# The gathered table in three bf16 parts, and the one-hot as the stationary operand of the group sums

**Profile.** The page is one execution under the profiler, slowest core; times in us unless marked ns, Lnnn a source line. Parts: engine busy times, 40 slices in busy tenths (PEclk is TensorE's granted clock), DMA queues, the critical chain, the costliest instruction groups (busy, mean ns, idle before and its releaser), DMA issues.

```text
span 2844.9 us, 37481 instructions
## 1 busy us (share of the span) xinstructions
PE 1920.3 (67%) x10315; PEld 1728.4 (61%) x10315; DVE 1322.6 (46%) x4841; ACT 469.9 (17%) x965; POOL 1646.9 (58%) x1679
## 2 busy tenths in 40 slices
PE   0588888888888898999999644444444444444444
PEld 0578788778878888888989533333333333343333
DVE  2899756665666566556566422222222222222221
ACT  0133322322222323323333200000000000000000
POOL 1000055544545556555666777777777777777776
PEclk9976566665666666656676755555555555555555
DMA  1333344433434444444444211122222222222222
GB/s 41 100 102 106 98 133 115 121 110 107 119 112 115 128 125 132 129 121 128 133 142 126 75 53 53 53 53 53 53 71 68 68 68 71 68 68 70 70 67 63
DMA packets 175477, 262.06 MB, mean 92 GB/s; under 512 B 36979, under 2 KB 112879, under 8 KB 175177
## 3 DMA queue, kind: packets, MB, share of 16 engines
q1 hardware_dynamic: 120501, 149.86, 17.5%
q0 software_dynamic: 53248, 109.16, 14.5%
q10 hardware_dynamic: 1520, 0.59, 0.1%
HBM read 240.22 MB, written 19.25 MB: 91 GB/s over the span
## 4 chain that ended last, share of the span: by engine, by line
PE 25%; issue 15%; DVE 6%; DVEq 4%; DMA 0%; ACT 0%; SPq 0%; ACTq 0%
PE p_g L674 20%; DVEq L964 3%; DVE arena L955 3%; PE p_sum L646 2%; DVE acc L968 2%; DVE x L1128 1%; PE p_hT L731 0%; PE p_hT L751 0%; PE p_mT L751 0%; PE p_pre L705 0%; PE p_hT L732 0%; DVEq L968 0%; PE p_agg L706 0%; PE p_mT L717 0%; PE p_sum L648 0%
## 5 line engine op out<-in xcount | busy, mean ns | idle before, releaser
L494 POOL DMA_INDIRECT arena<-table,source x1664 | 1629.9, 980 | 880.2 <-issue 461.8
L674 PE MATMUL p_g<-arena 128*128 128x112 f32 x3328 | 901.5, 423 | 770.7 <-issue 365.1
L674 PEld LDWEIGHTS p_g<-arena 128*128 128x128 f32 x3328 | 733.7, 306 | 916.2 <-issue 520.9
L646 PE MATMUL p_sum<-hot,split 128*128 128x56 f32 x3324 | 647.9, 354 | 111.9 <-DVE split L917 72.3
L646 PEld LDWEIGHTS p_sum<-hot,split 128*128 128x128 f32 x3324 | 623.6, 283 | 123.4 <-issue 117.6
L968 DVE TENSOR_TENSOR acc<-p_g,acc 128x112 f32 x640 | 175.7, 275 | 1036.0 <-PE p_g L674 898.8
L955 DVE TENSOR_SCALAR arena<-iota,local 128x112 f32<-128x112 f32 x1664 | 364.4, 292 | 0.1
L917 DVE TENSOR_TENSOR split<-arena,split 128x768 fp32r<-128x768 f32 x277 | 261.6, 944 | 0.0
L524 ACT CAST split<-arena 128x768 fp32r<-128x768 f32 x277 | 227.3, 826 | 164.7 <-PE p_sum L648 84.7
L483 POOL MEMSET acc<- 128x7424 f32 x1 | 6.3, 6285 | 302.4 <-PE p_g L664 302.4
L912 DVE TENSOR_TENSOR hot<-local,iota 128x336 fp32r<-128x336 f32 x277 | 138.9, 501 | 0.2
(11 more groups left out here) (144 smaller groups left out, 1243.5 us busy)
## 6 DMA issues: line engine op xcount, KB each, us to landing
arena<-in_edge_attr_dram SPq DMA_DIRECT2D x276, 384.0 KB, 3.3
arena<-table,source POOLq DMA_INDIRECT x1664
work<-in_x_dram SPq DMA_DIRECT2D x96, 128.0 KB, 3.4
table<-h SPq DMA_DIRECT2D x49, 128.0 KB, 3.5
x_dram<-x SPq DMA_DIRECT2D x49, 128.0 KB, 3.4
work<-x_dram SPq DMA_DIRECT2D x49, 128.0 KB, 2.5
out_dram<-x SPq DMA_DIRECT2D x48, 128.0 KB, 2.2
work<-in_dst_dram SPq DMA_DIRECT2D x1, 828.0 KB
```

The source lines that it names most:

```text
L494: pool.indirect_dma_start(rows2[:, slot], None, table[0:bound], bass.IndirectOffsetOnAxis(ap=source2[:, col:col + 1], axis=0)).then_inc(s_ ...
L646: pe.matmul(o[:, 0:W], split[:, g % SPLIT, h, t], hot[:, g % SPLIT, t], start=(t == 0 and h == 0), stop=(t == T - 1 and h == 1))
L674: pe.matmul(p_g[u % 2][:, m * W2:(m + 1) * W2], rows2[:, n % ROWS2], hot2[:, n % HOT2], start=begins, stop=ends).then_inc(s_mm, 1)
```

**Old kernel.**

| what | value |
| --- | --- |
| device time, median of 3 runs (lowest to highest) | 2859.34 us (2847.63 to 2859.83) |
| the profiled execution: device time, span | 2846.74 us, 2844.9 us |
| busy: TensorE matmul, weight load | 1920.3 us (67%), 1728.4 us (61%) |
| busy: VectorE, ScalarE, GpSimd | 1322.6 us (46%), 469.9 us (17%), 1646.9 us (58%) |
| L494, indirect gathers: number, mean | 1664, 980 ns |
| L674, matmul records of the gather tiles: number, mean | 3328, 423 ns |
| L646, matmuls of the group sums: number, mean | 3324, 354 ns |
| L648, matmuls that count: number, mean | 1662, 215 ns |

**Reference program.**

```python
h = relu(layernorm(x))
agg = segment_sum(edge_attr, dst) / max(count(dst), 1)
m = prelu(layernorm(concat(h, agg) @ W1 + b1) * gamma + beta)
x = x + m @ W2 + b2
h = relu(layernorm(x))
deg = count(dst)
norm = rsqrt(deg[src]) * rsqrt(deg[dst])
out = x + segment_sum(h[src] * norm[:, None], dst)
```

**Change tried.** A node's row in the table becomes three bf16 parts of 128 values (768 bytes in place of 512) whose sum is the fp32 value. ScalarE and VectorE make the parts; a gather tile is three bf16 matmuls into one accumulator, and its one-hot matrix is bf16 too. In the group sums the operands change places: the one-hot matrix is stationary (56 columns), the split rows move, with two more columns, one of ones, that give the counts; ScalarE copies the result out of PSUM, and two transposes turn it (`turn_group`) before VectorE adds it to the ring, two steps later than before. The gather sums have one PSUM bank in place of two. The phases are cut otherwise, gathers begin at step 66 in place of 62, and a unit holds three chunks in the phases of one class. The waits that gained `past(...)` belong to a fallback for other inputs, which shares its semaphores now.

```diff
-LAG_ADD = 3
+LAG_ADD = 5
-LAG_STORE = 35
+LAG_STORE = 38
-PHASES = ((0,), (1,), (2, 3), (4, 5, 6, 7), (8, 9, 10, 11, 12))
+PHASES = ((0,), (1,), (2,), (3, 4, 5), (6, 7, 8, 9, 10, 11, 12))
-GATHER_AT = 62
+GATHER_AT = 66
...
-        step = 2 if len(classes) == 1 else 1
+        step = max(1, PACE // len(classes))
...
-    unit_done_at = [GATHER_AT + (end - 1) // PACE + 2 for _, end in units]
+    unit_done_at = [GATHER_AT + (end - 1) // PACE + 1 for _, end in units]
...
             def sums(g):
                 pe.wait_ge(s_hot, g + 1)
-                wait(pe, s_add, g - 1)
-                o = p_sum[g % 2]
                 pe.wait_ge(s_hi, g + 1)
                 pe.wait_ge(s_lo, g + 1)
+                wait(pe, s_fw, g - 1)
                 for t in range(T):
                     for h in range(2):
-                        pe.matmul(o[:, 0:W], split[:, g % SPLIT, h, t], hot[:, g % SPLIT, t], start=(t == 0 and h == 0), stop=(t == T - 1 and h == 1))
-                for t in range(T):
-                    last = pe.matmul(o[0:2, CNT_AT:CNT_AT + W], ones_r[:], hot[:, g % SPLIT, t], start=(t == 0), stop=(t == T - 1))
+                        last = pe.matmul(p_sum[g % 2][0:W, 0:SW], hot[:, g % SPLIT, t], split[:, g % SPLIT, h, t],
+                                         start=(t == 0 and h == 0), stop=(t == T - 1 and h == 1))
                 last.then_inc(s_sum, 1)
+
+            def turn_group(g):
+                pe.wait_ge(s_fw, g + 1)
+                wait(pe, s_add, g)
+                pe.transpose(p_win[:, 0:W], fw[:, g % FW, 0:P], ident[0:W, 0:W])
+                pe.transpose(p_win[0:2, CNT_AT:CNT_AT + W], fw[:, g % FW, P:SW], ident[0:W, 0:W]).then_inc(s_win, 1)
...
+            def copy_sums(g):
+                act.wait_ge(s_sum, g + 1)
+                wait(act, s_win, g - FW + 1)
+                act.copy(fw[:, g % FW], p_sum[g % 2][0:W, 0:SW]).then_inc(s_fw, 1)
...
-                wait(pe, s_unit, u - 1)
-                pe.matmul(p_g[u % 2][:, m * W2:(m + 1) * W2], rows2[:, n % ROWS2], hot2[:, n % HOT2], start=begins, stop=ends).then_inc(s_mm, 1)
+                wait(pe, s_unit, u)
+                for a in range(3):
+                    last = pe.matmul(p_g[:, m * W2:(m + 1) * W2], rows2[:, n % ROWS2, a], hot2[:, n % HOT2],
+                                     start=(begins and a == 0), stop=(ends and a == 2))
+                last.then_inc(s_mm, 1)
...
-                pool.indirect_dma_start(rows2[:, slot], None, table[0:bound],
+                pool.indirect_dma_start(rows2[:, slot].rearrange("p a h -> p (a h)"), None, table[0:bound],
...
-                dve.tensor_scalar(hot2[:, n % HOT2], iota[:], local2[:, col:col + 1], None, ALU.is_equal).then_inc(s_hot2, 1)
+                dve.tensor_scalar(hot2[:, n % HOT2], iota_b[:], local2[:, col:col + 1], None, ALU.is_equal).then_inc(s_hot2, 1)
...
                 for j in range(NT):
-                    last = act.activation(h2[:, s, j], x1[:, s, j], ACT.Relu, scale=scale2[:, j:j + 1], bias=nb[:, 2, j:j + 1])
-                last.then_inc(S["h2"], 1)
+                    act.activation(h2[:, j], x1[:, s, j], ACT.Relu, scale=scale2[:, j:j + 1], bias=nb[:, 2, j:j + 1])
+                    last = act.activation(h2_parts[:, s, j, 0], x1[:, s, j], ACT.Relu, scale=scale2[:, j:j + 1], bias=nb[:, 2, j:j + 1])
+                last.then_inc(S["h2f"], 1)
+
+            def h2_mid(S, i, s):
+                k = 2 * i + s
+                act.wait_ge(S["rest"], past(S, "rest") + k + 1)
+                act.copy(h2_parts[:, s, :, 1], rest[:]).then_inc(S["mid2"], 1)
...
+            def h2_rest(S, i, s):
+                k = 2 * i + s
+                dve.wait_ge(S["h2f"], past(S, "h2f") + k + 1)
+                wait(dve, S["h2"], k, past(S, "h2"))
+                dve.tensor_tensor(rest[:], h2[:], h2_parts[:, s, :, 0], ALU.subtract).then_inc(S["rest"], 1)
+
+            def h2_low(S, i, s):
+                k = 2 * i + s
+                dve.wait_ge(S["mid2"], past(S, "mid2") + k + 1)
+                dve.tensor_tensor(h2_parts[:, s, :, 2], rest[:], h2_parts[:, s, :, 1], ALU.subtract).then_inc(S["h2"], 1)
...
-    args.append(nc.dram_tensor("table", (padded, h), F32, kind="Internal").ap())
+    args.append(nc.dram_tensor("table", (padded, 3 * h), BF16, kind="Internal").ap())
```

More of the change, by code:

```diff
@@ L19 @@
 SPLIT = 4
+FW = 4
+SW = P + 2
 NT = 2
@@ L178, in gnn_kernel @@
         ones = sb("ones", [P, 2])
-        ones_r = sb("ones_r", [P, 2], F32R)
+        fw = sb("fw", [W, FW, SW])
+        iota_b = sb("iota_b", [P, W2], BF16)
+        ident_b = sb("ident_b", [P, P], BF16)
         ones_b = sb("ones_b", [P, P], BF16)
@@ L205, in gnn_kernel @@
         x1 = sb("x1", [P, 2, NT, P])
-        h2 = sb("h2", [P, 2, NT, P])
+        h2 = sb("h2", [P, NT, P])
+        rest = sb("rest", [P, NT, P])
+        h2_parts = sb("h2_parts", [P, 2, NT, 3, P], BF16)
         slow_dst = sb("slow_dst", [1, P], I32)
@@ L209, in gnn_kernel @@
         slow_rows = local2[:, 0:P]
-        cnt_row = local2[0:1, P:P + NODES]
-        sums_g = [local2[:, P + NODES * (u + 1):P + NODES * (u + 2)] for u in range(2)]
+        slow_parts = local2[:, 0:3 * P // 2].bitcast(BF16).rearrange("p (a h) -> p a h", a=3)
+        cnt_row = local2[0:1, 2 * P:2 * P + NODES]
+        sums_g = local2[:, 2 * P + NODES:2 * P + 2 * NODES]
         work = sb("work", [P, 38 * P])
@@ L229, in gnn_kernel @@
         p_sum = [bank(f"p_sum{i}") for i in range(2)]
-        p_g = [bank(f"p_g{i}") for i in range(2)]
+        p_win = bank("p_win")
+        p_g = bank("p_g")
         p_hT = bank("p_hT")
@@ L267, in gnn_kernel @@
         s_sum = sem("group_summed")
+        s_fw = sem("group_copied")
+        s_win = sem("group_turned")
         s_add = sem("group_added")
@@ L291, in result_sems @@
         def result_sems(tag):
-            S = {name: sem(f"{tag}_{name}") for name in ("moved", "turned", "added")}
+            S = {name: sem(f"{tag}_{name}") for name in ("turned", "added")}
             for name in ("x1_in", "stored"):
@@ L297, in gnn_kernel, with wait, past @@
         block = ctx.enter_context(nc.Block())
-        def wait(eng, s, value):
+        def wait(eng, s, value, more=0):
             if not isinstance(value, int) or value > 0:
-                eng.wait_ge(s, value)
+                eng.wait_ge(s, value + more)
+        def past(S, name, u=None):
+            if S is S1 or S is R1 or name == "moved":
+                return 0
+            if u is None:
+                return NK * (2 if name == "pn" else 1)
+            return 16 * (slot_steps(u) + (NT - 1 if u == (NK - 1) % 2 and name in ("xa_in", "xb_in", "stored") else 0))
         def steps(step_ops, half):
@@ L350, in gnn_kernel @@
         S1 = step_sems("n")
-        S2 = step_sems("g")
+        S2 = dict(S1)
         R1 = result_sems("r")
-        R2 = result_sems("rg")
+        R2 = dict(R1, moved=sem("result_moved"))
         @block.sync
@@ L523, in upper @@
                 wait(act, s_sum, g - SPLIT + 1)
-                act.copy(split[:, g % SPLIT, 0], rows[:, g % RING]).then_inc(s_hi, 1)
+                act.copy(split[:, g % SPLIT, 0, :, 0:P], rows[:, g % RING]).then_inc(s_hi, 1)
+            def copy_sums(g):
+                act.wait_ge(s_sum, g + 1)
+                wait(act, s_win, g - FW + 1)
+                act.copy(fw[:, g % FW], p_sum[g % 2][0:W, 0:SW]).then_inc(s_fw, 1)
             def x_sd(S, i, s):
                 k = 2 * i + s
-                act.wait_ge(S["var"], k + 1)
-                wait(act, S["rstd0"], k)
+                act.wait_ge(S["var"], past(S, "var") + k + 1)
+                wait(act, S["rstd0"], k, past(S, "rstd0"))
                 act.activation(sd[:, 0], mv[:, 0, :, 1], ACT.Sqrt, bias=eps[:, 0:1]).then_inc(S["sd"], 1)
@@ L534, in norm_x @@
                 k = 2 * i + s
-                act.wait_ge(S["nb"], k + 1)
-                wait(act, S["hTp"], k)
+                act.wait_ge(S["nb"], past(S, "nb") + k + 1)
+                wait(act, S["hTp"], k, past(S, "hTp"))
                 for j in range(NT):
@@ L542, in copy_hT @@
                 k = 2 * i + s
[L543 to L546, removed]
+                act.wait_ge(S["hTp"], past(S, "hTp") + k + 1)
+                wait(act, S["pre"], k, past(S, "pre"))
+                wait(act, S["some"], k, past(S, "some"))
+                wait(act, S["any"], k, past(S, "any"))
                 act.copy(hTc[:], p_hT[:, 0:NT * P + NT]).then_inc(S["hT"], 1)
@@ L550, in copy_pre @@
                 k = 2 * i + s
[L551 to L552 removed]
+                act.wait_ge(S["pre"], past(S, "pre") + k + 1)
+                wait(act, S["midc"], k, past(S, "midc"))
                 act.copy(pre, p_pre[:, :].rearrange("p (j f) -> p j f", j=NT)).then_inc(S["prec"], 1)
[L554 to L555 removed]
+                act.wait_ge(S["any"], past(S, "any") + k + 1)
+                wait(act, S["rstd1"], k, past(S, "rstd1"))
```

(118 more changed lines are left out.)

125 lines of the change are left out of this document (62 added, 63 removed).

**Outcome.** Run time went up by 0.73%.

The changed kernel takes 2874.94 us (median of six runs, 2869.72 to 2877.69) against 2853.1 us before on the same chips: the ratio is 1.0073, with a 95% interval of 1.0053 to 1.0093. It is a little slower, where 2630 us was forecast.

The account below looks back on a forecast made before the run. TensorE was taken to bound the steps with gathers (GpSimd next), and GpSimd's gathers the tail. Minus 230 us in the steps and plus 15 us in the tail gave about 2635 us; predicted 2630 us, range 2515 to 2770.

Parts of the forecast that it names:

- TensorE's terms: Steps with groups and gathers: 12 matmuls 2.56 to about 1.3 us, transposes 0.6, nine bf16 matmuls 1.0; TensorE's step about 3.5 us.
- The step that failed: Some 217 steps from 372 to 1569 us: GpSimd limits at 4.0 us, 4.4 to 4.5 with waits; minus 230 us.
- the tail: After the groups, only gathers: some 1020 at 1.25 us do not shrink; 12 more gathers add 15 us.
- The first steps, without gathers: Start of the group sums: the first 62 steps have no gathers and keep their pace.
- The strongest way to be slower: GpSimd's gather time grows with the 768-byte row to 1.5 us, giving about 2930 us; slower overall had chance 0.07.

**Why the prediction was wrong.**

**Main cause.** The change leaves the gather sums one PSUM accumulator where there were two. Three gather tiles are worked off per step (a round), and in the phases of one class VectorE adds the windows of three tiles in one go (a unit). Such a phase has 128 tiles, which three does not divide, so in the second and third phase every round ends one unit and begins the next. In the middle of such a step TensorE stops until VectorE has read the places of three windows and added them; at 1000 us of the changed kernel this was 3.36 us, and for 2.1 us of it neither engine was busy. These 86 steps take 7.2 us, against 5.75 us before in the stretch from 600 to 1200 us. With nothing but the rounds aligned, each phase beginning a round of its own, the kernel took 2722 us in place of 2875, and the steps 5.48 us: 153 us less, more than the whole loss against before (22 us). With a second bank put back and the rounds left as they are it took 2747 us.

**TensorE's terms were right.** It was forecast that the 12 matmuls of a group fall from 2.56 to about 1.3 us, that the transposes cost 0.6 us, and that nine bf16 matmuls take 1.0 us in place of 1.39. In the changed kernel's step at 1000 us, from start to start, the 12 take 1.34 us and the transposes 0.38; six bf16 matmuls take 0.65 us to the next matmul, so nine take 0.97 us. These are the terms at the granted clock of 0.50, the lower level, from which the forecast was worked out.

**The step that failed** was the next one: with TensorE at 3.5 us and GpSimd at 4.0 us, "with waits I expect 4.4 to 4.5 us", for all 217 steps alike. It compared the busy times of engines, as if each ran free of the others, and gave no term to the accumulator, though the diff takes the second bank, moves TensorE's wait from the add of the unit before last to that of the last one, and moves the add one step earlier. In the fourth phase, where units and rounds agree and a round has one unit of one window, 4.23 us were measured, a little better than forecast. In the first phase, where they agree too and a unit has three windows, it was 5.47 us, in the second and third 7.2 us. What the earlier add costs by itself no run shows.

**The second term left out is VectorE's reads.** Before it adds the windows of a unit, VectorE's queue reads their places into registers. That is not counted as busy, so in the kernel before VectorE looked free, at 3.3 us of a 5.3 us step. With aligned rounds and the reads taken out (which leaves out the placing of the second sum) the kernel took 2574 us at 4.30 us a step, 148 us less than with aligned rounds alone; with the reads kept but set ahead of the wait it took 2654 us, 68 us less. With a second bank for the gather sums in place of aligned rounds the kernel took 2747 us at 5.56 us a step: the handoff had nearly gone, the reads had not. The page before has this time too, the DVEq of L964 with 3% of the chain, but nearly all of that lies in the tail behind the groups (7.2% of the stretch from 1600 to 2840 us), so it did not show what the reads cost in a step with a group.

The two terms, 153 and 148 us, are more than the 245 us by which the forecast was missed: with both gone the kernel is 56 us below 2630, since its step of 4.30 us is shorter than the 4.4 to 4.5 us forecast.

**The tail was right.** It was to grow by 12 gathers, 15 us, at an unchanged 1.25 us: 1264 us became 1279, with 401 gathers in 500 us against 400. The first steps, without gathers, were to keep their pace; they gained a little, 66 of them taking 278 us from the first group matmul to the first gather matmul where 62 took 275. The strongest way to be slower was said to be a longer gather of the 768-byte row; GpSimd's time for one stayed at 981 ns against 980, and the moved bytes, 91 GB/s against 67 in the tail, cost nothing there. So the way to be slower that was named was not the one that came.

Why the accumulator can't simply be cut in two halves of one bank: by the Trainium skill, PSUM — Partial Sum Buffer, section "PSUM bank collisions raise a hardware error", two engines may not access one bank in the same partitions at the same time, also at other addresses. No run here shows that; the run with the second bank shows what a bank of its own does.

**What to carry to other kernels.**

When a change gives up a second buffer between two engines, look in the program for where the last tile of one unit and the first of the next stand within a step: if they stand in one step, the producer stops in its middle until the consumer has taken the first unit, and the busy times of neither tell the step. Make units, rounds and phase lengths divide each other (153 us here), or keep two accumulators (128 us), and read what the consumer needs before it waits (145 us; the gains do not add up in full). A queue's own time (DVEq in the chain, idle time that ends in "issue") belongs into an engine's sum as soon as the engine above it gets faster.

**What the runs showed of the hardware.**

- Reading three places into registers on VectorE was worth 1.18 us of a step (5.48 to 4.30 us, with aligned rounds), while the three adds themselves are 0.27 us each. The profile does not count it as busy: VectorE's busy time was 3.8 us a step with the reads and 3.6 us without.
- At a granted clock of 0.50, the lower level, an fp32r matmul that moves 130 columns behind a 56-column load follows the next after 0.112 us (1.34 us for 12), against 0.213 us (2.56 for 12) with a 128-column load and 56 moved columns. The 56 columns behind a 2-column load took 0.047 us, so the load of the stationary side set the pace, and swapping the operands nearly halves it. At a granted clock of 1.00, at 1399 us of the changed kernel, the 12 took 0.80 us.
- An indirect gather of 128 rows costs GpSimd the same with 768 bytes a row as with 512 (981 and 980 ns).
